# An end split at column 320, TensorE kept busy in a reordered head, and a third buffer for the quantised weights

## The diff under test

Eight edits, all in one diff:

- Head: TensorE issues 20 throwaway bf16 products of 256 columns before the first load is there, and 18 more after the router's logits; the small label products move ahead of the dense product; the low-rank product `cat_` moves between the tiles of the dense product's second half.
- ScalarE evaluates the first convolution tile's base before the dummy Silu that loads its table.
- `q_raw` has three buffers instead of two. To make room, `gexp`, `lows`, `Hg`, `sp`, `xa` and `parts` share memory with `LM`.
- `sum_squares` is issued after the next gate projection, except in the last such round.
- The end's halves are 320 and 192 columns in the second layer, the norm and the down product.
- A GpSimd scaling step of the norm is folded into VectorE's.
- The rounding of the two halves of `x3` swaps ScalarE and VectorE.
- The maximum of the three chunks of `h` is taken as they come.

```diff
+X2_COLS = ((0, 320), (320, DM - 320))
+WARM_START, WARM_LOAD = 20, 18
+TURN_SLOTS = 3
...
-        q_raw = [sb(f"q_raw{i}", [P, FP], BF16) for i in range(2)]
+        q_raw = [sb(f"q_raw{i}", [P, FP], BF16) for i in range(TURN_SLOTS)]
...
-                need(pool, turned[u % 2], turns_before(u))
+                need(pool, turned[u % TURN_SLOTS], turns_before(u))
...
-            pool.wait_ge(rmsf_done, 1)
-            GP.tensor_scalar(fst[:, 12:13], fst[:, 2:3], 1.0 / QMAX, 1.0, ALU.mult, ALU.mult).then_inc(rmsf_done, 1)
...
+            act.wait_ge(conv_loaded, CONV_LOADS)
+            conv_in(0, bc_index(0) + 1)
+
             act.wait_ge(dt_act, 4)
             A(au[:, 0:1], ex[:, 0:1], ACT.Silu)
-
-            act.wait_ge(conv_loaded, CONV_LOADS)
-            conv_in(0, bc_index(0) + 1)
...
-            A(x3[:, 0:DM // 2], x3[:, 0:DM // 2], ACT.Copy, scale=fst[:, 4:5], bias=ROUND).then_inc(x3_low, 1)
+            A(x3[:, DM // 2:DM], x3[:, DM // 2:DM], ACT.Copy, scale=fst[:, 4:5], bias=ROUND).then_inc(x3_high, 1)
...
-            V.tensor_tensor(fst[:, 3:4], fst[:, 10:11], fst[:, 11:12], ALU.max).then_inc(norm_steps, 1)
+            V.tensor_scalar(fst[:, 3:4], fst[:, 10:11], fst[:, 11:12], 1.0 / QMAX, ALU.max, ALU.mult).then_inc(norm_steps, 1)
...
-            V.tensor_scalar(x3[:, DM // 2:DM], x3[:, DM // 2:DM], fst[:, 4:5], ROUND, ALU.mult, ALU.add).then_inc(x3_high, 1)
+            V.tensor_scalar(x3[:, 0:DM // 2], x3[:, 0:DM // 2], fst[:, 4:5], ROUND, ALU.mult, ALU.add).then_inc(x3_low, 1)
...
+            dve.wait_ge(h_steps, 2)
+            V.tensor_scalar(fst[:, 6:7], fst[:, 9:10], fst[:, 10:11], 1e-8 * QMAX, ALU.max, ALU.max).then_inc(h_steps, 1)
             product(2)
             greatest(2)
-            dve.wait_ge(h_steps, 3)
-            V.tensor_reduce(fst[:, 6:7], fst[:, 9:12], AX.X, ALU.max).then_inc(h_steps, 1)
             dve.wait_ge(h_steps, 4)
-            V.tensor_scalar(fst[:, 8:9], fst[:, 6:7], 1.0 / QMAX, 1e-8, ALU.mult, ALU.max).then_inc(h_steps, 1)
+            V.tensor_scalar(fst[:, 8:9], fst[:, 11:12], fst[:, 6:7], 1.0 / QMAX, ALU.max, ALU.mult).then_inc(h_steps, 1)
...
+            def keep_awake(products):
+                for _ in range(products):
+                    M(psO[:, 0:2 * P], warm[:, 0:P], warm[:], start=True, stop=True)
+            pe.wait_ge(warm_ready, 1)
+            keep_awake(WARM_START)
             pe.wait_ge(x_loaded, 16)
...
             M(psS[0][:, 0:NE], keep_src[0:1, :], lang_row[:], start=False, stop=True).then_inc(logits_done, 1)
-            for half in range(2):
+            keep_awake(WARM_LOAD)
+            pe.wait_ge(consts, 7)
+            pe.wait_ge(head_loaded, HEAD_LOADS)
+            turn(psT[:, P:P + 2], hrow[:], ident[0:2, 0:2])
+            pe.wait_ge(label_ready, 1)
+            M(psT[:, P + 2:P + 2 + NL], keep_src[0:1, :], lab_row[:], start=True, stop=True).then_inc(label_done, 1)
+            def dense(half, banks):
                 pe.wait_ge(cwt_loaded[half], 16)
-                for o in range(KT):
+                for o in banks:
                     for k in range(half * KT // 2, (half + 1) * KT // 2):
                         M(psC[o][:, 0:SEQ], cwt[:, k, o * P:(o + 1) * P], xT[:, k, :], start=k == 0, stop=False)
...
+            dense(0, range(KT))
+            dense(1, range(0, 1))
             pe.wait_ge(cat_loaded, 16)
             for k in range(KT):
                 last = M(psS[1][:, 0:SEQ], cat_[:, k, :], xT[:, k, :], start=k == 0, stop=k == KT - 1)
             last.then_inc(low_done, 1)
+            dense(1, range(1, 2))
             pe.wait_ge(gexp_done, 1)
             pe.wait_ge(dt_act, 1)
             turn(psT[:, 0:SEQ], gexp[:].rearrange("p e r -> p (e r)"), ident[:]).then_inc(gt_done, 1)
+            dense(1, range(2, KT))
...
-                if q >= 2 and q % 2 == 0:
+                if q == NQ - 2:
                     sum_squares(q // 2 - 1)
...
                 if q < NQ - 2:
                     project_gate(q + 1)
+                if 2 <= q < NQ - 2 and q % 2 == 0:
+                    sum_squares(q // 2 - 1)
```

More of the change, by code:

```diff
@@ L132, in build @@
         in_tail, in_late = [in_wq[0], in_wq[0] + 4 * slot], [in_wq[0] + 4 * slot, in_wq[1]]
+        LM, in_LM = region_of(lambda: [sb(f"LM{i}", [P, QH, SEQ], F32) for i in range(2)])
         idi = sb("idi", [1, 1], I32)
@@ L141, in build @@
         st = {n: sb("s_" + n, [P, 1], F32) for n in "diff k1 k2 e den w1 w2".split()}
-        gexp = sb("gexp", [P, NE, RC], F32)
-        lows = sb("lows", [P, SEQ], F32)
-        Hg = sb("Hg", [P, SEQ], F32)
+        gexp = sb("gexp", [P, NE, RC], F32, in_LM)
+        warm = sb("warm", [P, 2 * P], BF16)
+        lows = sb("lows", [P, SEQ], F32, in_LM)
+        Hg = sb("Hg", [P, SEQ], F32, in_LM)
         hT = sb("hT", [P, KT, SEQ], F32)
@@ L148, in build @@
                                                   "au ex lg u one_e back inv zero".split())
-        sp, xa = (sb("t_" + n, [P, SEQ], F32) for n in "sp xa".split())
-        parts = sb("parts", [P, PARTS, SEQ], BF16)
+        sp, xa = (sb("t_" + n, [P, SEQ], F32, in_LM) for n in "sp xa".split())
+        parts = sb("parts", [P, PARTS, SEQ], BF16, in_LM)
         rows = sb("rows", [PARTS * PICK, QH, SEQ], BF16)
@@ L157, in build @@
         G = sb("G", [P, NG, SEQ], F32)
-        LM = [sb(f"LM{i}", [P, QH, SEQ], F32) for i in range(2)]
         X = [sb(f"X{i}", [P, QH, HP], F32) for i in range(2)]
@@ L227, in build @@
         stored = sem("stored")
-        consts, dve_consts = sem("consts"), sem("dve_consts")
+        consts, dve_consts, warm_ready = sem("consts"), sem("dve_consts"), sem("warm_ready")
         logits_done, route, route_exp, gexp_done = (sem("logits_done"), sem("route"), sem("route_exp"),
@@ L244, in build @@
         raw_stats, raw_round, raw_kept = sem("raw_stats"), sem("raw_round"), sem("raw_kept")
-        turned = [sem(f"turned{i}") for i in range(2)]
+        turned = [sem(f"turned{i}") for i in range(TURN_SLOTS)]
         wsT_ready, wsT_kept = sem("wsT_ready"), sem("wsT_kept")
@@ L271, in turns_before @@
         def turns_before(u):
-            return 16 * sum(turns_of(v) for v in range(u % 2, u, 2))
+            return 16 * sum(turns_of(v) for v in range(u % TURN_SLOTS, u, TURN_SLOTS))
         block = ctx.enter_context(nc.Block())
@@ L306, in turn_raw @@
                         n = GU_UNIT * u + i
-                        sy.dma_start_transpose(guT[:, :, n * P:(n + 1) * P], q_raw[u % 2][:, i * DM:(i + 1) * DM]
-                                               ).then_inc(turned[u % 2], 16)
-                else:
-                    sy.dma_start_transpose(wdT[:, :, (u - N_GU) * P:(u - N_GU + 1) * P], q_raw[u % 2][:]
-                                           ).then_inc(turned[u % 2], 16)
+                        sy.dma_start_transpose(guT[:, :, n * P:(n + 1) * P], q_raw[u % TURN_SLOTS][:, i * DM:(i + 1) * DM]
+                                               ).then_inc(turned[u % TURN_SLOTS], 16)
+                else:
+                    sy.dma_start_transpose(wdT[:, :, (u - N_GU) * P:(u - N_GU + 1) * P], q_raw[u % TURN_SLOTS][:]
+                                           ).then_inc(turned[u % TURN_SLOTS], 16)
             sy.dma_start(xT[:], x_t).then_inc(x_loaded, 16)
@@ L363, in _ @@
             for half in range(2):
-                cols = slice(half * DM // 2, (half + 1) * DM // 2)
+                cols = slice(X2_COLS[half][0], sum(X2_COLS[half]))
                 sy.wait_ge(out_done, half + 1)
@@ L447, in keep_raw @@
                 pool.wait_ge(raw_round, u + 1)
-                need(pool, turned[u % 2], turns_before(u))
+                need(pool, turned[u % TURN_SLOTS], turns_before(u))
                 n = GU_UNIT * DM if u < N_GU else FP
-                nc.gpsimd.tensor_scalar(q_raw[u % 2][:, 0:n], raw[u % RAW_SLOTS][:, 0:n], 1.0, -ROUND, ALU.mult, ALU.add).then_inc(raw_kept, 1)
+                nc.gpsimd.tensor_scalar(q_raw[u % TURN_SLOTS][:, 0:n], raw[u % RAW_SLOTS][:, 0:n], 1.0, -ROUND, ALU.mult, ALU.add).then_inc(raw_kept, 1)
             def select_lora():
@@ L503, in conv_in @@
                     n = QT * c + i
-                    last = A(cv[c % 2][:, i, :], psH[c % 2][:, i * P:(i + 1) * P], ACT.Identity,
-                             bias=cb[:, n:n + 1], scale=cw[:, n, PAD:PAD + 1])
-                last.then_inc(conv_base, 1)
+                    A(cv[c % 2][:, i, :], psH[c % 2][:, i * P:(i + 1) * P], ACT.Identity,
+                      bias=cb[:, n:n + 1], scale=cw[:, n, PAD:PAD + 1]).then_inc(conv_base, 1)
             def conv_act(c):
@@ L618, in _ @@
                 act.wait_ge(x2_ready, half + 1)
-                A(sqx[:, half * DM // 2:(half + 1) * DM // 2], psX[half][:, 0:DM // 2], ACT.Square,
+                a, m = X2_COLS[half]
+                A(sqx[:, a:a + m], psX[half][:, 0:m], ACT.Square,
                   accum_out=fst[:, (0, 14)[half]:(1, 15)[half]]).then_inc(ssqf_done, 1)
             act.wait_ge(norm_steps, 10)
```

(39 more changed lines are left out.)

## The computation

```python
c = x @ W.T + 2 * einsum(x, gates_top2, A, B)            # L0_cond: routed low-rank layer, 512 -> 512
y = mamba2(c, in_proj_w, conv_w, ...)                    # 16 groups q of 8 heads, 4-tap conv, gated, normed
x = x + y @ out_proj_w.T                                 # out_proj summed over 16 groups
z = x @ W2.T + 0.5 * (x @ lora_A[label]) @ lora_B.T      # L0_cond2
z = z * rsqrt(mean(z * z) + 1e-6) * rms_w
q, s = round(z / s), max(|z|) / 127                      # int8 range, per token
Wgq, Wuq, Wdq = rows of Wg, Wu, Wd quantised the same way
h = silu((q @ Wgq.T) * s * wsg) * ((q @ Wuq.T) * s * wsu)
q2, s2 = round(h / s2), max(|h|) / 127
out = x + (q2 @ Wdq.T) * s2 * wsd
```

## The kernel as it stood

| | before |
|---|---|
| median of 3 runs | 278.95 us (278.24 to 280.19) |
| the profiled execution's own time; its span | 278.12 us; 276.4 us |
| TensorE busy | 260.7 us (94%) |
| VectorE / ScalarE / GpSimd busy | 212.7 / 132.3 / 83.2 us |
| 8.30 to 18.50 us | TensorE busy 9.63 us, granted clock 1.00, DMA 348 GB/s |
| 26.00 to 57.00 us | TensorE busy 28.83, VectorE 27.95, DMA 337 GB/s |
| 57.00 to 106.00 us | TensorE busy 47.74 of 49.00, DMA 290 GB/s |
| 106.00 to 235.00 us | TensorE busy 128.41 of 129.00, granted clock 1.00, DMA 304 GB/s |
| 250.00 to 276.00 us | TensorE busy 22.12, VectorE 14.00 of 26.00 |
| input weight loads | 36 of 1 MB, median 10.8 us from issue to landing |
| chain that ended last | PE 63%, DMA 16%, DVE 10% of the span |

### One profiled run, no edit

How to read it: one execution, slowest core, us unless ns; L and a number is a source line. 1 busy time by engine, 2 the same in 40 slices (tenths; PEclk the granted TensorE clock), 3 DMA queues, 4 the chain that set the end, 5 groups by cost and what they waited for, 6 DMA issues and landing times.

```text
span 276.4 us, 5019 instructions; the slowest of 8 cores (274.7 to 276.4 us)
## 1 busy us (share of the span) xinstructions
PE 260.7 (94%) x1859; PEld 206.5 (75%) x1859; DVE 212.7 (77%) x534; ACT 132.3 (48%) x274; POOL 83.2 (30%) x126
## 2 busy tenths in 40 slices
PE   3799799999999997999999999999999999999995
PEld 3789798998787876787877878787878777546444
DVE  2313799999699769786997899699969998633494
ACT  1017445785636265436645473626265456522220
POOL 1006140034060505133850605061543712200140
PEclk9999999999999999999999999999999999999999
DMA  7999999999999999999999999999999990403401
GB/s 139 364 329 334 344 325 347 335 336 301 134 272 318 338 291 359 306 337 327 313 338 281 357 289 372 247 394 244 399 327 307 344 241 31 152 2 92 157 0 42
DMA packets 30376, 74.37 MB, mean 269 GB/s; under 512 B 19715, under 2 KB 20143, under 8 KB 23439
## 3 DMA queue, kind: packets, MB, share of 16 engines
q1 hardware_dynamic: 30055, 73.82, 89.2%
q0 software_dynamic: 144, 0.20, 0.2%
q10 hardware_dynamic: 152, 0.02, 0.0%
HBM read 69.33 MB, written 0.37 MB: 252 GB/s over the span
## 4 chain that ended last, share of the span: by engine, by line
PE 63%; DMA 16%; DVE 10%; ACT 3%; POOL 3%; SPq 2%; issue 1%; POOLq 0%; DVEq 0%; ACTq 0%
PE psG L982 15%; PE psH L982 14%; PE psO L1058 14%; DMA guT<-q_raw 13%; DVE cv L716 5%; PE psY L1030 4%; DMA cwt<-cond_wt 3%; PE psH L1058 3%; PE psS L1009 2%; PE psT L1021 2%; POOL q_raw L451 2%; SPq L307 2%; PE psH L959 1%; ACT cv L504 1%; PE psH L1194 1%
## 5 line engine op out<-in xcount | busy, mean ns | idle before, releaser
L982 PE MATMUL psH<-hT,wq 128*128 128x128 f32 x640 | 74.9, 275 | 2.2 <-DVE cv L716 2.2
L982 PEld LDWEIGHTS psH<-hT,wq 128*128 128x128 f32 x640 | 72.9, 192 | 2.8 <-DVE cv L716 2.8
L716 DVE SCALAR_TENSOR_TENSOR cv<-psH,cw,cv 128x127 f32<-128x127 f32 (+2 forms) x240 | 63.1, 337 | 4.6 <-ACT cv L504 3.7
L982 PE MATMUL psG<-hT,wq 128*128 128x128 f32 x512 | 61.3, 278 | 0.0
L982 PEld LDWEIGHTS psG<-hT,wq 128*128 128x128 f32 x512 | 58.4, 192 | 2.2 <-issue 2.2
L504 ACT ACTIVATE cv<-psH,cb,cw 128x128 f32<-128x128 f32 x80 | 30.1, 456 | 51.3 <-PE psH L982 51.3
L1058 PE MATMUL psO<-wo,xn 128*128 128x512 f32 x112 | 50.6, 593 | 0.0
L451 POOL TENSOR_SCALAR q_raw<-raw 128x1024 bf16<-128x1024 f32 (+1 forms) x15 | 17.5, 1166 | 94.8 <-DMA guT<-q_raw 89.4
L731 DVE TENSOR_TENSOR_SCAN LM<-psS,keep_gt 128x512 f32<-128x512 f32 x32 | 37.2, 1202 | 0.0
L1058 PEld LDWEIGHTS psO<-wo,xn 128*128 128x128 f32 x112 | 20.1, 190 | 19.8 <-issue 16.2
L535 ACT ACTIVATE xn<-xg,ncol 128x128 f32<-128x128 f32 x64 | 20.4, 389 | 29.2 <-DVE xg L755 29.2
(11 more groups left out here) (216 smaller groups left out, 246.1 us busy)
## 6 DMA issues: line engine op xcount, KB each, us to landing
wq<-in_w SPq DMA_DIRECT2D x36, 1024.0 KB, 10.8
wo<-out_w SPq DMA_DIRECT2D x16, 1024.0 KB, 13.5
raw<-w_gate_up SPq DMA_DIRECT2D x11, 512.0 KB, 11.8
raw<-w_down SPq DMA_DIRECT2D x4, 704.0 KB, 9.8
gu_s<-ws_dram SPq DMA_DIRECT2D x1, 1408.0 KB, 7.9
cwt<-cond_wt SPq DMA_DIRECT2D x2, 512.0 KB, 7.5
c2wt<-cond_wt SPq DMA_DIRECT2D x1, 1024.0 KB, 5.7
guT<-q_raw SPq DMA_TRANSPOSE x22, 10.4
```

What stands on the lines that cost most here:

```text
L716: V.scalar_tensor_tensor(cv[c % 2][:, i, back_:SEQ], psH[c % 2][:, i * P:i * P + SEQ - back_], cw[:, QT * c + i, k:k + 1], cv[c % 2][:, i, ...
L982: last = M(ps[:, t * P:(t + 1) * P], wq[i % W_SLOTS][:, k, t * P:(t + 1) * P], hT[:, k, :], start=k == 0, stop=k == KT - 1)
```

## A guess before measuring

TensorE was taken to set the time, busy nearly throughout 106 to 235 us, with a chain feeding it before. Gains of 4.5 + 1.7 + 0.7 = 6.9 us gave 272.0 us, 8 in 10 between 269.3 and 275.3.

## Measured

Run time went down by 1.2%.

The changed kernel takes 275.86 us (median); the ratio to the kernel before is 0.9878, 95% interval 0.9834 to 0.9922, or 3.4 us less. The time is some 1.7 us longer than the span of its slowest core.

The account below looks back on a forecast made before the run.

Parts of the forecast that it names:

- The head, 4.5 us: Kernel start: throwaway products bring TensorE to the fast rate by the first tile, halving 9.5 us of products; 4.5 us taken.
- The sums of squares, 1.7 us: TensorE's waits for GpSimd's sums, 1.9 us, removed by the third buffer and later sums of squares; 1.7 us taken.
- The end, 0.7 us: Kernel end: 192-column second part shortens four steps by a quarter, a GpSimd step goes, first rounding on quicker engine; 0.7 us.
- The rival, 277.5 us: Loop already DMA-paced: earlier start lost waiting for weight tiles; end's 0.7 us and part of sums' wait remain; no separate chance.

## Looking back

### Why the prediction was wrong

The forecast was 272.0 us, 6.9 us faster, as a sum of 4.5 us in the head, 1.7 us for TensorE's waits for the sums of squares and 0.7 us in the end. Measured was 275.86 us, 3.4 us faster (ratio 0.9878, 0.9834 to 0.9922).

**Main cause of the outcome.** The time is that of the slowest of eight cores, and the change's gain in the head reaches only the cores on which TensorE's matmuls become fast early and stay fast. Behind the first gate projection (26.6 us after the first projection of all) every core of the changed kernel that ran at full clock from there on takes the same 226.6 us; in front of it a core loses up to some 4 us (41.85 to 46.10 us in the traces) when the throwaway products themselves run slowly or when TensorE idles before the dense tiles. In six executions in which no core's mean granted clock was below 0.99 the median core ended at 270.2 us and the slowest at 272.5 to 274.2. With 36 throwaway products in one stretch instead of 20 and 18 around the router's product, and the label products behind the first dense tiles, all eight cores ended within 268.4 to 270.4 us in two such executions, and the kernel took 272.08 and 272.12 us, against 275.91 us for the change on the same chip. That is about the forecast's 272.0 us, reached once the head was fast on every core.

**The head, 4.5 us: the step that failed.** The prediction sized it from the slow and fast rates of like matmuls on one core, then took off a little "because the 38 throwaway products, if they run slowly themselves, hold up the logits and the first dense tile". The rates were right: four tiles took 0.61 us where they were fast, 1.06 us where not. A lucky core even gained 5.3 us (first gate projection from 47.53 to 42.23 us). The mistake was to treat an unreliable effect as a mean, when a maximum over eight cores takes the worst. On the slowest core the head gave about nothing: 274.1 us less 226.6 us puts its first gate projection at 47.5 us, an estimate, not seen in a trace, against 46.84 to 47.94 us before. With no throwaway product the slowest of four cores, on another chip, still ended at 273.3 to 274.2 us, and the median core at 273.2 us. Those cores also ran at a granted clock of 0.81 from about 25 to 39 us, which cost some 0.9 us; with that set aside, the products as placed help the typical core by some 2 us and the slowest by nothing that shows.

**What was overlooked.** The prediction read the head as a chain of TensorE alone. In the kernel before, VectorE waited on every core for the small load `ncol`, which lands at 30 to 32 us, ahead of the taps of the convolution's second tile; that wait gathered cores whose first projection began anywhere between 17.52 and 20.94 us. The change moves it, in one line that neither the prediction nor the list of edits names. That the 4.5 us were not lost there was luck as far as the prediction goes. With the wait put back, cores ended at 274.4 to 278.6 us (the same four cores of the kernel before: 274.0 to 278.2); TensorE idled through the wait and came back at a granted clock of 0.50. So the line lets the gain of the head through, and with it the scatter.

**The sums of squares, 1.7 us: right for the one core it was read on.** TensorE waited 1.9 us for GpSimd's sums on the slowest core before, 0.4 us on one other and not at all on six. The loop from the first gate projection to its end took 202.16 us on that slowest core and 200.16 to 200.96 on the others, against 200.16 to 200.17 us on the cores of the change. So the term is 2.0 us there and 0 to 0.8 us elsewhere, and as the next slowest core of that execution ended 1.2 us earlier (275.2 against 276.4 us), the time could gain no more than that from this term alone. No wait for the sums is left in the change. All this is read from the traces; no run isolated it.

**The end, 0.7 us: 0.4 us of it came.** The end chain went from 26.85 to 26.41 us on the same core. The forecast took a quarter off each step of the second part; steps of 192 columns took 0.35 and 0.41 us where 256 columns took 0.41 and 0.48, some 15% off.

**The rival, 277.5 us: wrong mechanism.** The prediction's rival was a loop already paced by the DMA, in which the earlier start is lost. It was not: on core 2 of the change TensorE is busy 49.00 of the 49 us from 57 to 106 us, and no wait for a weight tile stands in its list. With the 36 products in one stretch, the slowest core waited 1.0 us for weight tiles in the whole run.

For the slowest core the sum is then about 0 + 2.0 + 0.4 us from 276.4 us, the slowest before in its profile, which gives 274.0 us; the six executions gave 272.5 to 274.2. The slowest core before and the slowest after are not the same core, so this adds up the parts and proves none of them.

**Still open.** No trace caught a core of the change that ends at 274.1 us; those caught with late or slowed matmuls ended at 271.4 to 272.7 us, and with the label products moved back one ended at 273.5. Over all executions of the change nine cores ended at 274.0 to 274.2 us, and eight of them have a mean granted clock of 1.00, while all but one of the 21 cores with 0.992 to 0.994 ended by 272.9 us. As the rows read 1.00 through the slow matmuls of a kernel's start, this fits matmuls that got fast late and not a later drop; it is not shown. Nor was the one stretch of 36 products run without moving the label products too. Even so, two cores of the kernel with both ended late, at 271.5 and 273.3 us, in executions that have no trace.

### What to carry to other kernels

Where the time is the slowest of several cores, read every prediction's term on all cores: an effect that comes at a time of its own on each core is worth its worst case, not its mean. Before counting a gain at the front, look for the wait that gathers the cores afterwards; as long as it stands, the gain is lost in it, and once it is gone, so is the cover for stragglers. Throwaway products in one unbroken stretch served better here than the same in two parts around a narrow product; and a wait for a small load between them and the real products, 1.90 us on one core of the change, was followed by half the clock there.

### What the runs showed of the hardware

- The granted clock in the rows is 1.00 at the start of the traces although the matmuls there take up to twice as long (four tiles in 1.06 us before, from 8 us on); later drops do show, as 0.50, that is 1.2 of 2.4 GHz, beside the same 1.06 us. At the start of a kernel, go by the durations.
- The same 20 products took 3.68 to 4.45 us and the 18 behind them 2.14 to 4.02 us, by core and execution. The Trainium skill ("TensorE: Matmul & The Clock Gate", section "What's actually happening") calls the slow state the default, which activity releases, and the number of slow matmuls at a kernel's start variable from run to run. The traces agree, for the cores of one execution: on core 4 of the change the 18 products took 3.53 us, on core 2 of the same execution 2.14.
- An idle stretch of 1.5 to 2.5 us in front of the dense tiles cost the clock on some cores (core 3 of the change: 1.90 us idle, 0.50 from 12 to 14 us) and not on others: of two cores of the change that idled 1.5 us, in two executions, one was at 0.50 from 12 to 14 us, while the other's tiles stayed at 0.61 us.
- A load of 0.5 KB, issued at 2.5 us on core 3 of the change, was awaited until 10.3 us there, and until 8.6 to 11.1 us on the cores that waited for it. One of 32 KB, issued behind weight tiles of 1 MB, took 20.1 to 21.5 us to land.
- Apart from the two levels above, granted clocks of 0.81 stand in the rows: on the four compared cores of the run with no throwaway products from 25 to 35 us, and with them the same stretch of the kernel took 27.5 instead of 26.6 us.
